# Graph attention, then attention: the GAT mask added by TensorE, f1 and the leaky slope applied by ScalarE, and new orders

## The edit

The mask of both GAT layers is put into PSUM by a product of the bf16 identity with the bf16 mask, and the transposes that spread f2 add to it. ACT reads PSUM with `Prelu`, f1 as its bias and 0.01 as its slope; DVE is left with the maximum. The subtractions that make the low parts of the head weights go from DVE to GpSimd. The feature product takes its high by high terms first and waits for the low parts later. x comes in four loads in place of two, the pick matrix comes with the attention vectors, and the setup of masks is divided in two. All orders, banks and fill counts are new. The core of the diff (the tables of order and banks are cut to the rows that matter here):

```diff
     "tensor": [
...
-        ("features2", (14, 15, 17, 19, 21, 23, 28, 35)),
-        ("scores1", (16, 18, 20, 22, 24, 34, 37, 76)),
-        ("transpose_p1", (27, 30, 39, 45, 46, 51, 54, 87)),
+        ("features2", (8, 9, 10, 17, 30, 31, 32, 67)),
+        ("scores1", (14, 15, 16, 24, 34, 36, 41, 74)),
+        ("transpose_p1", (22, 25, 35, 44, 47, 51, 68, 85)),
...
 FILL = {
-    ("spread_a", 0): 14,
-    ("features0", 0): 5,
+    ("spread_a", 0): 9,
+    ("features0", 0): 4,
+    ("features0", 1): 2,
+    ("features2", 0): 2,
 }
...
+            load_x(0)
             for h in range(GH):
                 sp.dma_start(w_in[:, h, :, :], w_heads[h]).then_inc(s_win[h], 16)
-            sp.dma_start(xt[:, 2:, :, :], x_t1).then_inc(s_xt[1], 16)
+                if h == 1:
+                    load_x(1)
+            load_x(2)
+            load_x(3)
...
             def features(g, c):
-                pe.wait_ge(s_xsplit, g + 1)
+                heads = -(-min((c + 1) * CW, HF) // F)
+                pe.wait_ge(s_xhi, g + 1)
                 if g == 0:
-                    pe.wait_ge(s_wlo, -(-min((c + 1) * CW, HF) // F))
+                    pe.wait_ge(s_whi, heads)
                     if c == CH - 1:
                         pe.wait_ge(s_fold, 1)
...
                 for k in range(KT):
-                    mm(dst[:, 0:CW], lo[:, k, :], w_hi[:, k, cols], start=(k == 0), stop=False)
-                    mm(dst[:, 0:CW], hi[:, k, :], w_lo[:, k, cols], start=False, stop=False)
-                    last = mm(dst[:, 0:CW], hi[:, k, :], w_hi[:, k, cols], start=False, stop=(k == KT - 1))
+                    mm(dst[:, 0:CW], hi[:, k, :], w_hi[:, k, cols], start=(k == 0), stop=False)
+                pe.wait_ge(s_xsplit, g + 1)
+                for k in range(KT):
+                    mm(dst[:, 0:CW], lo[:, k, :], w_hi[:, k, cols], start=False, stop=False)
+                if g == 0:
+                    pe.wait_ge(s_wlo, heads)
+                for k in range(KT):
+                    last = mm(dst[:, 0:CW], hi[:, k, :], w_lo[:, k, cols], start=False, stop=(k == KT - 1))
...
             def scores1(g):
...
+                mm(dst.rearrange("p (h n) -> p h n", n=N), ident_bf[:, :],
+                   gat_mask[:, :].unsqueeze(1).to_broadcast([128, GH, N]), start=True, stop=False, skip_group_check=True)
                 for h in range(GH):
-                    last = transpose(dst[:, h * N:(h + 1) * N],
-                                     wh[g % R_WH][:, F2_AT + h:F2_AT + h + 1].to_broadcast([128, 128]), ident)
+                    last = mm(dst[:, h * N:(h + 1) * N], wh[g % R_WH][:, F2_AT + h:F2_AT + h + 1].to_broadcast([128, 128]),
+                              ident, start=False, stop=(h == GH - 1), is_transpose=True, skip_group_check=True)
...
+            def leaky1(g):
+                b = g % R_E1
+                act.wait_ge(s_s1, g + 1)
+                wait(act, s_p1tmm, g - R_E1 + 1)
+                for h in range(GH):
+                    last = activation(e1[b][:, h, :], tile("s1", g)[:, h * N:(h + 1) * N], ACT.Prelu,
+                                      bias=wh[g % R_WH][:, F1_AT + h:F1_AT + h + 1], alpha=LEAKY)
+                last.then_inc(bank_of("s1", g), 1)
...
-            def scores1(g):
...
-                for h in range(GH):
-                    last = V.scalar_tensor_tensor(out=e1[b][:, h, :], in0=tile("s1", g)[:, h * N:(h + 1) * N],
-                                                  scalar=wh[g % R_WH][:, F1_AT + h:F1_AT + h + 1], in1=gat_mask[:, :],
-                                                  op0=ALU.add, op1=ALU.add)
...
-                leaky(e1[b][:, :, :], e1[b][:, :, :]).then_inc(s_lk1, 1)
...
+            def w_heads_lo(h):
+                pool.wait_ge(s_whi, h + 1)
+                P.tensor_tensor(w_lo[:, :, h * F:(h + 1) * F], w_in[:, h, :, :],
+                                w_hi[:, :, h * F:(h + 1) * F].bitcast(fp32), ALU.subtract).then_inc(s_wlo, 1)
```

More of the change, by code:

```diff
@@ L12 @@
         ("spread_a", (0, 1, 2, 3)),
[7 rows of a table removed]
-        ("features_out_a", (44, 47, 53, 58, 81, 84, 92, 101)),
-        ("features_out_b", (49, 50, 55, 69, 82, 86, 102, 105)),
[3 rows of a table removed]
[L25 to L30, removed]
[6 rows of a table removed]
-        ("out_projection", (139, 154, 168, 176, 177, 184, 190, 191)),
[7 rows of a table added]
@@ new lines @@
+        ("features_out_a", (42, 45, 48, 70, 81, 87, 88, 106)),
+        ("features_out_b", (43, 46, 53, 71, 83, 91, 94, 108)),
[3 rows of a table added]
+        ("transpose_gat", (61, 72, 73, 90, 107, 109, 120, 123)),
+        ("ffn_up", (76, 92, 111, 126)),
+        ("ffn_down", (79, 80, 95, 97, 118, 124, 129, 131)),
+        ("transpose_x1", (103, 104, 114, 115, 130, 133, 146, 151)),
+        ("keys", (110, 122, 145, 161)),
+        ("queries", (116, 125, 144, 159)),
[6 rows of a table added]
+        ("out_projection", (153, 154, 157, 171, 174, 183, 190, 191)),
@@ L38 @@
     ],
     "scalar": [
-        ("x_hi", (0, 1, 7, 8, 9, 20, 22, 28)),
-        ("w_heads_hi", (2, 3, 4, 5)),
[3 rows of a table removed]
-        ("attn_hi", (23, 24, 26)),
[6 rows of a table removed]
[L52 to L58, removed]
@@ L59 @@
-        ("q_out", (123, 134, 157, 167)),
-        ("k_out", (129, 138, 153, 169)),
[4 rows of a table removed]
-        ("rb_out", (141, 152, 158, 164, 171, 176, 182, 186)),
+        ("x_hi", (0, 3, 9, 10, 13, 14, 16, 30)),
+        ("w_heads_hi", (1, 2, 5, 6)),
[10 rows of a table added]
+        ("wo_out", (61, 62, 73, 100, 113, 120, 124, 138)),
[3 rows of a table added]
+        ("attn_hi", (75, 81, 99)),
+        ("exp_gat", (78, 95, 96, 114, 131, 133, 144, 149)),
+        ("gt_out", (88, 101, 102, 119, 137, 139, 150, 152)),
+        ("hidden_out", (105, 121, 141, 156)),
@@ L66 @@
+        ("x1t_hi_out", (135, 136, 143, 146, 164, 166, 171, 175)),
+        ("k_out", (140, 151, 169, 183)),
+        ("q_out", (148, 154, 172, 184)),
[4 rows of a table added]
+        ("rb_out", (163, 165, 173, 185, 186, 192, 201, 202)),
     ],
     "vector": [
-        ("x_lo", (0, 2, 9, 10, 11, 18, 27, 31)),
+        ("x_lo", (0, 4, 7, 8, 10, 11, 12, 20)),
         ("split_a", (1,)),
[L70 to L73, removed]
[26 rows of a table removed]
@@ L100 @@
-        ("v_out", (176, 178, 181, 186, 225, 241, 244, 265)),
-        ("at_norm", (182, 210, 220, 236, 249, 260, 273, 275)),
[4 rows of a table removed]
-        ("final_norm", (194, 233, 246, 261, 266, 274, 284, 285)),
+        ("fold_heads", (2, 3, 5, 6)),
+        ("masks", (9,)),
+        ("max1", (13, 15, 22, 27, 28, 32, 35, 54)),
+        ("fold_out", (14, 17, 19, 21)),
[3 rows of a table added]
+        ("late_masks", (30,)),
[18 rows of a table added]
+        ("v_out", (154, 158, 162, 176, 207, 220, 222, 235)),
+        ("at_norm", (160, 167, 189, 208, 209, 227, 238, 240)),
[4 rows of a table added]
@@ L107 @@
+        ("final_norm", (196, 197, 202, 224, 229, 239, 249, 250)),
     ],
     "gpsimd": [
-        ("attn_lo", (0, 1, 2)),
-        ("x_beta", (3, 4, 5, 6, 7, 8, 9, 10)),
[5 rows of a table removed]
+        ("w_heads_lo", (0, 1, 2, 3)),
+        ("attn_lo", (4, 6, 8)),
+        ("gat_b2", (5, 9, 11, 17, 24, 26, 31, 34)),
+        ("x_beta", (7, 10, 12, 18, 23, 25, 32, 35)),
[4 rows of a table added]
     ],
@@ L120 @@
     "a": (0, 1, 2, 3),
[10 rows of a table removed]
-    "gat": (3, 4, 2, 0, 0, 1, 4, 7),
-    "gt": (2, 5, 3, 7, 6, 6, 6, 6),
-    "hid": (6, 0, 1, 1),
[14 rows of a table removed]
[10 rows of a table added]
+    "gat": (7, 7, 0, 3, 7, 1, 3, 4),
[13 rows of a table added]
+    "hid": (5, 4, 4, 6),
+    "k": (7, 6, 1, 2),
+    "q": (6, 4, 3, 5),
 }
@@ L198, in tile_places, with gat_then_attention_kernel @@
     return places
-def gat_then_attention_kernel(nc: bass.Bass, x_t0, x_t1, x, adj, consts, w_heads, a_heads, w_out, a_out, w_ffn, w_attn,
+def gat_then_attention_kernel(nc: bass.Bass, x_t0, x_t1, x_t2, x_t3, x, adj, consts, w_heads, a_heads, w_out, a_out, w_ffn, w_attn,
                               rows, bias_rows, out):
@@ L244, in gat_then_attention_kernel @@
         R_GT, R_HID, R_Y1, R_X1T, R_QK, R_V, R_E3, R_P3T, R_AT, R_Y3, R_FIN = 2, 2, 4, 2, 2, 3, 3, 2, 2, 3, 3
-        const = sb("const", [128, 128 + NF + 3 * KT])
+        const = sb("const", [128, 128 + 3 * KT])
         ident = const[:, 0:128]
-        pick_in = const[0:64, 128:128 + NF]
-        cols = const[:, 128 + NF:].rearrange("p (b t) -> p b t", t=KT)
+        cols = const[:, 128:].rearrange("p (b t) -> p b t", t=KT)
         b1c, bqc, bkc = (cols[:, i, :] for i in range(3))
@@ L266, in gat_then_attention_kernel @@
         bias = sb("bias", [128, 2, F])
-        raw_a, a_rows = sb("raw_a", [64, F]), sb("a_rows", [64, F], fp32r)
-        pick = sb("pick", [64, NF], fp32r)
+        raw_a, a_pick = sb("raw_a", [64, F + NF]), sb("a_pick", [64, F + NF], fp32r)
+        a_rows, pick = a_pick[:, 0:F], a_pick[:, F:]
         folded = sb("folded", [128, KT, NF])
```

(116 more changed lines are left out.)

## The program it belongs to

```python
def _gat_heads(x, adj, W, a):          # 4 heads, then again with 1 head
    O = W.shape[-1]
    Wh = jnp.einsum('bnf,hfo->bhno', x, W)
    f1 = jnp.einsum('bhno,ho->bhn', Wh, a[:, :O])
    f2 = jnp.einsum('bhno,ho->bhn', Wh, a[:, O:])
    e = f1[:, :, :, None] + f2[:, :, None, :]
    e = jnp.where(e > 0, e, LEAKY_ALPHA * e)
    e = jnp.where(adj[None, None] > 0, e, NEG_INF)
    attn = jax.nn.softmax(e, axis=-1)
    return jnp.einsum('bhnm,bhmo->bhno', attn, Wh)
...
h = jax.nn.elu(_gat_heads(enc_inputs, adj, W_heads, a_heads))
h = jnp.transpose(h, (0, 2, 1, 3)).reshape(B, N, -1)
out = jax.nn.elu(_gat_heads(h, adj, W_out[None], a_out[None])[:, 0])
y = jnp.maximum(out @ w1 + b1, 0.0) @ w2 + b2 + out
x = _layernorm(x + (layer norm of y with gamma and beta))
x = _layernorm(x + (masked attention of x with 8 heads))     # Wq, Wk, Wv, Wo
```

## Baseline

| | |
|---|---|
| measured time | 179.73 us (179.43 to 180.17) |
| the profiled execution: time, span of its slowest core | 179.1 us, 177.3 us |
| spans of the 8 cores | 173.6 to 177.3 us |
| PE, DVE, ACT, POOL busy | 161.2, 131.5, 109.6, 37.7 us |
| leaky pass on DVE (L822) | 16 instructions, 10.2 us busy |
| the chain that ended last | PE 70%, DVE 13%, issue 8%, DMA 4% |

### Its profile

How to read it: one execution, slowest core, us unless ns; L and a number is a source line. 1 busy time by engine, 2 the same in 40 slices (tenths; PEclk the granted TensorE clock), 3 DMA queues, 4 the chain that set the end, 5 groups by cost and what they waited for, 6 DMA issues and landing times.

```text
span 177.3 us, 4530 instructions; the slowest of 8 cores (173.6 to 177.3 us)
## 1 busy us (share of the span) xinstructions
PE 161.2 (91%) x1163; PEld 135.8 (77%) x1163; DVE 131.5 (74%) x397; ACT 109.6 (62%) x377; POOL 37.7 (21%) x55
## 2 busy tenths in 40 slices
PE   5779999859999999999999999999899999999860
PEld 2239999749998888879878787888787889787640
DVE  1287978998999645567975687389949996679963
ACT  3324457576998735995444724777664797967900
POOL 0000005991000000130232145114331242011112
PEclk9965999978999999999999999999999999999996
DMA  4999991000000000000000000000000001000111
GB/s 137 227 308 274 226 326 63 0 0 0 6 0 6 0 0 0 0 4 0 4 0 4 0 2 0 2 4 2 4 2 25 8 0 37 0 21 12 59 35 59
DMA packets 4600, 8.23 MB, mean 46 GB/s; under 512 B 416, under 2 KB 2784, under 8 KB 4448
## 3 DMA queue, kind: packets, MB, share of 16 engines
q1 hardware_dynamic: 4208, 7.73, 14.8%
q10 hardware_dynamic: 368, 0.20, 0.6%
HBM read 6.89 MB, written 1.05 MB: 45 GB/s over the span
## 4 chain that ended last, share of the span: by engine, by line
PE 70%; DVE 13%; issue 8%; DMA 4%; ACT 1%; DVEq 1%; POOLq 0%; ACTq 0%
PE psum L487 16%; PE psum L475 9%; PE psum L432 4%; PE psum L522 4%; PE psum L434 4%; PE psum L433 4%; DMA const<-consts 4%; PE psum L594 3%; DVE e L822 2%; PE psum L506 2%; PE psum L614 2%; PE psum L622 2%; PE psum L550 2%; PE psum L531 2%; PE psum L582 2%
## 5 line engine op out<-in xcount | busy, mean ns | idle before, releaser
L487 PE MATMUL psum<-wout,em_all 128*128 128x258 f32 x128 | 30.1, 382 | 0.0
L771 ACT ACTIVATE e_all<-psum,nb 128x128 f32<-128x128 f32 x64 | 22.6, 382 | 6.9 <-DVE nb L1023 5.1
L1110 POOL TENSOR_TENSOR rstd<-ve,neg_half 128x1 f32<-128x1 f32 x24 | 14.1, 587 | 59.8 <-DVE ve L971 59.7
L487 PEld LDWEIGHTS psum<-wout,em_all 128*128 128x128 f32 x128 | 23.5, 190 | 3.4
L432 PE MATMUL psum<-w_hi,xt_lo 128*128 128x344 f32 x48 | 17.4, 364 | 2.4 <-DVE xt_lo L827 1.4
L663 ACT ACTIVATE wh<-psum 128x344 f32<-128x344 f32 x24 | 11.0, 466 | 10.4 <-PE psum L434 10.4
L475 PE MATMUL psum<-p1t,wh 128*128 128x128 f32 x128 | 16.8, 282 | 0.2 <-ACT p1t L677 0.2
L475 PEld LDWEIGHTS psum<-p1t,wh 128*128 128x128 f32 x128 | 16.1, 198 | 0.5 <-issue 0.4
L433 PE MATMUL psum<-w_lo,xt_hi 128*128 128x344 f32 x48 | 16.4, 342 | 0.0
L434 PE MATMUL psum<-w_hi,xt_hi 128*128 128x344 f32 x48 | 16.4, 341 | 0.0
L670 ACT ACTIVATE e<-e,nm 128x128 f32<-128x128 f32 x32 | 12.6, 406 | 5.6 <-DVE nm L915 5.6
(11 more groups left out here) (128 smaller groups left out, 398.5 us busy)
## 6 DMA issues: line engine op xcount, KB each, us to landing
em_all<-w_heads SPq DMA_DIRECT2D x4, 256.0 KB, 6.8
wout<-w_out SPq DMA_DIRECT2D x1, 1024.0 KB, 12.3
xn<-x SPq DMA_DIRECT2D x1, 1024.0 KB, 15.9
out<-fin SPq DMA_DIRECT2D x8, 128.0 KB, 1.8
xt<-x_t SPq DMA_DIRECT2D x1, 768.0 KB, 9.2
ffn_w<-w_ffn SPq DMA_DIRECT2D x1, 768.0 KB, 14.9
gt<-w_attn SPq DMA_DIRECT2D x2, 256.0 KB, 12.3
row<-rows SPq DMA_DIRECT2D x1, 384.0 KB, 13.8
```

The lines of the kernel that those rows point to most:

```text
L487: last = mm(dst, em[g % R_EM][:, t, :], wout[:, t, :], start=(t == 0), stop=(t == HT - 1))
L771: last = activation(e3[g % R_E3][:, i, :], tile(f"sc{r}", g)[:, t * N:(t + 1) * N], ACT.Exp, bias=nb3[g][:, i:i + 1], accum_out=sum3[g][:, ...
L1110: P.tensor_tensor(rstd[i][g][:, :], ve[i][g][:, :], neg_half[:, :], ALU.pow).then_inc(s_rstd[i], 1)
```

## A guess before measuring

TensorE was taken as the bound, busy 130.13 of 133.40 us. Gains of 5.7 us (waits, slow clock, start), less mask products and likely new small waits, netted -3.4 us: 176.3 us, range 172.5 to 180.5.

## On the chip

Faster: a run takes 4.3% less time than it did.

The changed kernel took 171.81 us (median of 4 runs, 171.6 to 172.96) against 179.73 us for the kernel before beside it (median of 3 runs, 179.43 to 180.17): a ratio of 0.957, 95% interval 0.951 to 0.963.

The account below looks back on a forecast made before the run.

Parts of the forecast that it names:

- The start gains 1.03 us and about 1 us more.: First feature product: high products no longer wait for low parts, gaining the 1.03 us wait and about 1 us more, estimated.
- About 1 us of slow clock.: Products behind the hole, at half clock until about 40 us: removing the waits ahead also saves about 1 us.
- the hole near 38 us: TensorE's waits ahead of 38.20 us, 1.37 us for normalised scores and 1.37 us for x's low part, blamed on DVE.
- DVE's score chain blocks, and moving it takes away 2.7 us of waits.: Ahead of 38.20 us: x's low part queues behind DVE's score chain; moving it and asking graph 0's scores earlier gains 2.7 us.
- The 10.9 us that 32 score additions were said to take from DVE: DVE's score chain: it loses 32 score additions of 340 ns, 10.9 us, and the leaky pass behind them.
- every wait ahead of 38 us to end on DVE: TensorE's few idle places, all ahead of 38.20 us: each was said to end on DVE, 1.03, 1.37 and 1.37 us.
- Costs: Mask products on TensorE, 2.3 us likely, 3.1 at most; 40 leaky passes on ACT, 15 us, leaving it below TensorE.
- The rival that would have made it slower: ACT: Prelu and exp not sharing a table, up to four 1.28 us loads a graph, 41 us, near 190 us; slower: 0.19.

## Afterwards

### Why the prediction was wrong

The direction was right and the size was not: 176.3 us was predicted, with a range from 172.5 to 180.5 us, and the kernel took 171.81 us, 0.957 of the time before where 0.98 had been forecast.

**The main cause.** TensorE begins its real work about 4 us earlier, nearly all of it at full clock, and nothing behind it takes the time back. In a core that had kept its clock before, the first feature product moved from 12.87 to 8.94 us, 3.93 us, and the span fell by 4.0 us; the waits that went away behind the start (2.1 us) and the mask products that came (2.2 us) cancel there. In the other core that had kept its clock, 3.33 of 4.6 us are the start, and 1.91 us a wait of TensorE for ACT that is gone. In the slowest core another 3.1 us or so were products at 1.2 GHz: of the 7.3 us by which the longest span fell, 4.0 are the start and 3.1 the clock. Two parts of the change do this: the setup (high products that don't wait for low parts, low parts of the weights on GpSimd instead of behind DVE's masks, earlier spreading and folding) and a step that only the order tables show, ACT's rounding of the attention weights, moved from between the copies of features out of PSUM (27.81 us in the slowest core) to 57.7 us and later. With these two alone, the score chain still on DVE and the other orders of before, the kernel took 172.77 us, 0.966 (0.957 to 0.974). The setup without the moved step took 178.89 us, 0.997: ACT stood 5.28 us for the load of the attention weights. The moved step with the setup of before took 177.33 us, 0.989. The gain needs both.

**"The start gains 1.03 us and about 1 us more."** This step failed, by its size. I took the wait that stood in front of the first product of one core, 1.03 us, and guessed the rest. That wait measures only what the products of ones left idle; the other cores had 1.6 to 2.6 us. What bounds the start is the low part of the second head's weights on DVE, queued behind masks that the first scores need more than 10 us later. Measured: 3.93 us in core 2 and 4.04 us from slowest to slowest core.

**"About 1 us of slow clock."** This failed by its size too. It counted only the stretch behind the hole near 38 us. The first products, 13.35 to 17 us, also came every 0.29 us, and six of eight cores had such a stretch: together about 3.1 us of the slowest core. More products of ones alone brought all cores to full clock there and gave only 0.994, because PE then waited up to 3.6 us behind ACT's rounding of the attention weights; with that step moved as well the kernel took 175.62 us, 0.980.

**"DVE's score chain blocks, and moving it takes away 2.7 us of waits."** The waits went away, but not for that reason. (The 10.9 us that 32 score additions were said to take from DVE count overlaps: the group is busy 8.9 us in the row before.) With the chain left on DVE and the two parts above, PE waited for DVE nowhere between 10 and 45 us in the slowest core, though DVE was busy 9.75 of the 10 us from 30 to 40 us. With the setup of before, and ACT's rounding of the attention weights as the only step moved, PE waited 0.22 us at most in any core from 20 to 46 us, where it had waited 1.37 and 1.37 us in the slowest core. So most of the hole came from where that rounding stood in ACT's list, and not from the length of DVE's chain; a slower clock in that run can account for 0.8 us of it (in a core that had it for 9 us). The prediction took every wait ahead of 38 us to end on DVE because it read one core: in two others of the same profile PE had waited 1.91 and 1.59 us for ACT at that step. With the new setup and the rounding left in its place, the hole stayed at 1.7 to 2.6 us in the cores that ACT's load did not hold up.

What the chain's move and the rest of the new orders add is the step from 0.966, with the two parts alone, to the whole change's 0.957, about 1.5 us by the medians of the ratios; their intervals overlap, so it may be nothing. The profiles put it at the two ends of the kernel: from the first feature product to PE's last, the run with the two parts alone took 154.8 us and the whole change 155.3 us, but the former started 1.1 us later in its slowest core, and 6.2 us in place of 5.4 followed PE's last product. With the chain back on DVE and the rest of the change kept, the kernel took 180.42 us; with the setup and the chain on ACT in the orders of before, 192.7 us. In both a part stood in orders made without it, and in the second the rounding of the attention weights also stood in its old place, so neither prices the chain. The chain on ACT in old orders with the rounding moved was not tried.

**Costs.** These were near. The 512-column mask products take about 0.22 us each and the 128-column ones about 0.06 us, 2.2 us together where 2.3 was called likely. Prelu took 399 ns and 12.1 us in all where 15 were expected, and ACT, busy 93.62 of 126.41 us, stayed below TensorE. The rival that would have made it slower, table loads between Prelu and exp, did not come: there is one load in the trace, 1283 ns, as before.

The page that bears on the wait which ate the setup's gain is the Trainium skill's "TensorE: Matmul & The Clock Gate", section "Architectural detail: the array is 16× 32×32, not 1× 128×128": it says that ACT and DVE are strict first-in, first-out. The trace agrees: feature copies whose input was ready stood behind ACT's 5.28 us wait for a load that they don't need.

### What to carry to other kernels

When a change makes the start faster, walk down each engine's list behind it and look for steps that wait for a load or another fixed time; a step that waited 0.0 us before in the slowest core can take the whole gain (0.997 instead of 0.966 here), and it may show as a wait in another core of the same profile (1.91 us here). Read the start in all cores: the wait in front of one core's first product hides behind filler and clock. A core at full clock shows what the start is worth without the clock, but take more than one, since other gains and costs can cancel in it. A wait names the engine that came last, not the step that made it late: here it said DVE, and moving a step of ACT closed it. A headline of a change is not its mechanism; put single parts into the old order as well as taking them out of the new one, since a part taken out of an order made for it measures the order too, and a part put into an order made without it does so as well.

### Unexpected from the hardware

- The cores of one program differ in clock at the start though they run the same steps, and the length of the wait ahead doesn't tell which. In the kernel before, cores 2 and 5 kept 1.00 from 10 to 46 us with a wait of 2.64 and 1.58 us ahead of their first feature product; core 3, with waits of 0.57 and 1.90 us, fell to 0.50 for products behind them.
- The granted clock in the records can stand at 1.00 where products are slow. With the new setup and the rounding moved, products of 344 columns came every 0.29 us in the slowest core from 11.35 to 12.5 us (0.16 us from 13.9 us on), with a recorded clock of 1.00 throughout. At the start the step from product to product is the surer sign.
- A granted clock of 0.81, neither 1.2 nor 2.4 GHz, held for 14 to 16 us on one die, and for some 7 us on the other, in the two runs with the step of ACT moved and the setup of before, while PE was busy without a gap; it then went back to 1.00. At 0.81 products of 344 columns come every 0.177 us (0.16 us at 1.00), so 15 us of it cost 15 x (1 - 0.16 / 0.177), about 1.5 us. In two other runs (the setup alone, and the score chain back on DVE) one die had it for 4 to 8 us. In the profiles of before, after and the run at 172.77 us it does not appear between 10 and 46 us, though TensorE worked as densely. The Trainium skill's "TensorE: Matmul & The Clock Gate", section "Part 1: The HAM clock gate", has a peak-current limiter that takes a whole die to 13/16 of the clock and holds it there while the load lasts. 0.81 agrees with the 13/16; the holding does not, since in the run with that step alone moved the clock went back to 1.00 while TensorE was busy 7.79 of the 8 us from 38 to 46 us, and these runs don't show why it came in some of them only.
- The subtraction that makes a low part of 512 columns took 1281 ns on GpSimd and 685 ns on DVE. It was still the better place: PE waited 0.56 us for it, once in the slowest core and twice in core 2, where DVE's queue had cost 1.0 to 2.6 us.
